# Packing the routed rows by halves of 128: 35 tiles a part instead of 40

**Trace summary.** How to read it: one execution, slowest core, us unless ns; L and a number is a source line. 1 busy time by engine, 2 the same in 40 slices (tenths; PEclk the granted TensorE clock), 3 DMA queues, 4 the chain that set the end, 5 groups by cost and what they waited for, 6 DMA issues and landing times.

```text
span 741.4 us, 19125 instructions
## 1 busy us (share of the span) xinstructions
PE 638.6 (86%) x6890; PEld 548.7 (74%) x6890; DVE 598.8 (81%) x1185; ACT 446.6 (60%) x867; POOL 428.3 (58%) x333
## 2 busy tenths in 40 slices
PE   6579579989958887789999999898999999999960
PEld 4356456766636657678999999798999999998950
DVE  4499589998985867697888888687999989999962
ACT  1032053543322455487888888786888888888840
POOL 0111012112115758788888788348888888888884
PEclk9899889999988999799999999999999999999995
DMA  8614135355443214311344444334444433221222
GB/s 301 239 44 152 50 117 195 117 168 170 132 123 98 51 47 114 88 39 42 86 126 130 119 132 124 97 109 107 124 130 126 125 93 86 63 62 51 65 63 56
DMA packets 108138, 80.87 MB, mean 109 GB/s; under 512 B 20173, under 2 KB 103437, under 8 KB 107792
## 3 DMA queue, kind: packets, MB, share of 16 engines
q1 hardware_dynamic: 87568, 62.96, 28.0%
q0 software_dynamic: 20480, 16.68, 9.2%
HBM read 41.98 MB, written 37.36 MB: 107 GB/s over the span
## 4 chain that ended last, share of the span: by engine, by line
POOL 39%; PE 25%; issue 15%; DVE 13%; ACT 3%; DMA 3%; SPq 0%; POOLq 0%; DVEq 0%; ACTq 0%
POOL x_slots L448 21%; POOL w L457 17%; PE pre_ps L586 2%; PE y_ps L516 2%; DVE flow L979 2%; PE y_ps L654 2%; PE y_ps L655 2%; PE y_ps L656 2%; PE pre_ps L640 2%; PE pre_ps L642 2%; PE pre_ps L641 2%; DVE st L944 1%; PE pre_ps L551 1%; DVE flow L1004 1%; PE xp_ps L577 1%
## 5 line engine op out<-in xcount | busy, mean ns | idle before, releaser
L813 ACT ACTIVATE flow<-pre_ps,b,down 128x256 f32<-128x256 f32 (+1 forms) x576 | 277.3, 561 | 36.4 <-PE pre_ps L642 14.3
L457 POOL DMA_INDIRECT w<-y_slots,pos x128 | 203.7, 1592 | 57.4 <-issue 38.4
L654 PE MATMUL y_ps<-whi,flow 128*128 (+1 forms) x1152 | 208.8, 224 | 7.8 <-DVE flow L1170 7.7
L448 POOL DMA_INDIRECT x_slots<-w,pos x128 | 183.1, 1431 | 50.2 <-issue 50.2
L656 PE MATMUL y_ps<-whi,flow 128*128 (+1 forms) x1152 | 207.3, 222 | 0.0
L655 PE MATMUL y_ps<-wlo,flow 128*128 (+1 forms) x1152 | 207.2, 222 | 0.0
L1170 DVE SCALAR_TENSOR_TENSOR flow<-flow,up 128x1024 f16<-128x1024 f32 (+1 forms) x144 | 182.2, 1265 | 0.5
L1163 DVE TENSOR_SCALAR flow<-flow,up 128x1024 f16<-128x1024 f32 (+1 forms) x144 | 119.2, 828 | 53.8 <-ACT flow L813 29.3
L654 PEld LDWEIGHTS y_ps<-whi,flow 128*128 128x128 f16 (+1 forms) x1152 | 135.2, 117 | 14.2 <-DVE flow L1170 6.3
L655 PEld LDWEIGHTS y_ps<-wlo,flow 128*128 128x128 f16 (+1 forms) x1152 | 135.5, 118 | 0.9
L656 PEld LDWEIGHTS y_ps<-whi,flow 128*128 128x128 f16 (+1 forms) x1152 | 135.6, 118 | 0.0
(11 more groups left out here) (159 smaller groups left out, 1103.2 us busy)
## 6 DMA issues: line engine op xcount, KB each, us to landing
x_slots<-zeros SPq DMA_DIRECT2D x40, 256.0 KB, 5.3
xr_in<-x_slots SPq DMA_DIRECT2D x80, 128.0 KB
y_slots<-flow SPq DMA_DIRECT2D x80, 128.0 KB, 2.6
flow<-in_x SPq DMA_DIRECT2D x12, 750.0 KB, 6.7
w<-in_rw SPq DMA_DIRECT2D x2, 2048.0 KB, 9.0
x_tok<-xsplit SPq DMA_DIRECT2D x16, 250.0 KB
w<-x_tok SPq DMA_DIRECT2D x2, 2000.0 KB
out<-h_all SPq DMA_DIRECT2D x16, 250.0 KB
```

The costliest lines, as they stand in the source:

```text
L448: nc.gpsimd.indirect_dma_start(x_slots[h], bass.IndirectOffsetOnAxis(ap=pos[0:T, b, k:k + 1], axis=0), rows_all[0:T, b, :], None).then_inc ...
L457: nc.gpsimd.indirect_dma_start(gat[0:T, g % GBUF, b, k, :], None, y_slots[h], bass.IndirectOffsetOnAxis(ap=pos[0:T, g * GROUP + b, k:k + 1 ...
L654: nc.tensor.matmul(dsts[t], h, hi, start=first and f == 0, stop=False)
L813: last = nc.scalar.activation(gel[:, par, f * TILE:f * TILE + n], pre_ps[:, par, f // 2, (f % 2) * TILE:(f % 2) * TILE + n], ACT.Gelu, bia ...
```

**Timings so far.**

- median of 3 runs: 748.13 us (745.5 to 748.63)
- the profiled execution: its time, its span: 743.18 us, 741.4 us
- PE, DVE, ACT, POOL busy in the span: 86%, 81%, 60%, 58%
- chain that ended last: POOL, PE, issue, DVE: 39%, 25%, 15%, 13%
- of it the scatters (L448), the gathers (L457): 21%, 17%

**Computes.**

```python
t = x.reshape(-1, 128)                     # 8000 tokens
shared = sum of 2 shared experts, each: gelu(t @ sw1.T + sb1) @ sw2.T + sb2
probs = softmax(t @ gate_w.T + gate_b)     # 8 routed experts
top_v, top_i = top_k(probs, 2)
routed = sum over the 2 choices: top_v * (gelu(t @ rw1[i].T + rb1[i]) @ rw2[i].T + rb2[i])
out = h + shared + routed                  # hidden width 512
```

**Patch.** A tile of 256 slots is two halves of 128. For each part, the slots of an expert are now filled in halves: an expert with an odd number of halves puts its last half into one of up to four mixed tiles, which come first in the part; the pairs of halves fill the tiles behind them, one expert a tile. That makes 35 tiles a part, 70 in all and 35 pairs of routed tiles. The first four tiles of each part are always treated as mixed: two experts' numbers are loaded, the up products and the activation run in halves of 128 columns, and the output's bias is added a half at a time. The boundary between the parts now falls inside the pair 17: tile 34 is the last of part 0, tile 35 the first of part 1. The routing has more small steps on VectorE (`route_slots`, `tile_table`). The diff, cut to its core:

```diff
@@ -31,13 +31,14 @@
 SUB = TILE // P
 PART_GROUPS = (8, 8)
 PART_B = [n * GROUP for n in PART_GROUPS]
-PART_TILES = [(n * T * TOP + E * (TILE - 1)) // TILE for n in PART_B]
-PART_TILES = [n + n % 2 for n in PART_TILES]
+PART_HALVES = [(n * T * TOP + E * (P - 1)) // P for n in PART_B]
+PART_TILES = [-(-n // SUB) for n in PART_HALVES]
+MIXED = E // SUB
 MAXB = max(PART_B)
 PTILES = max(PART_TILES)
 NTILES = sum(PART_TILES)
 SLOTS = NTILES * TILE
...
-CLEAR = 2 * TILE
+CLEAR = 5 * TILE
...
+        def part_of(u):
+            return (0, u) if u < PART_TILES[0] else (1, u - PART_TILES[0])
+
+        def is_mixed(u):
+            return part_of(u)[1] < MIXED
+
+        def experts_of(engine, u):
+
+            if is_mixed(u):
+                h, m = part_of(u)
+                return load_values(engine, mixed_ex[0:1, h, m, :])
+            return load_values(engine, tile_ex[0:1, u:u + 1]) * SUB
+
+        def experts_of_two(engine, u):
+            if is_mixed(u) or is_mixed(u + 1):
+                return [experts_of(engine, u), experts_of(engine, u + 1)]
+            return [[e] * SUB for e in load_values(engine, tile_ex[0:1, u:u + 2])]
...
             def slot_rows(slots, n, par):
-                h = 0 if n * 2 < PART_TILES[0] else 1
-                return slots[h][bass.ds((n * 2 + par - h * PART_TILES[0]) * TILE, TILE), :].rearrange("(s p) n -> p s n", p=P)
+                h, local = part_of(n * 2 + par)
+                return slots[h][bass.ds(local * TILE, TILE), :].rearrange("(s p) n -> p s n", p=P)
...
             wait_scattered(0)
             for n in range(NTILES // 2 + 3):
-                if n == PART_TILES[0] // 2:
-                    wait_scattered(1)
                 for par in range(2):
+                    if n * 2 + par == PART_TILES[0]:
+                        wait_scattered(1)
...
-                eng.wait_ge(s_yst[par], 16 * PART_TILES[0] // 2)
+                eng.wait_ge(s_yst[par], 16 * ((PART_TILES[0] + 1 - par) // 2))
...
-            def unit_up(u, par, x_hi, x_lo, n, col):
+            def unit_up(u, par, x_hi, x_lo, n, cols):
 
                 done(eng, s_gelu, u - 1)
+                m = n // len(cols)
                 for f in range(FC):
-                    dst = pre_ps[:, par, f // 2, (f % 2) * TILE:(f % 2) * TILE + n]
-                    hi, lo = part(0, 0, col, f), part(1, 0, col, f)
-                    nc.tensor.matmul(dst, hi, x_hi, start=True, stop=False)
-                    nc.tensor.matmul(dst, hi, x_lo, start=False, stop=False)
-                    last = nc.tensor.matmul(dst, lo, x_hi, start=False, stop=True)
+                    for t, col in enumerate(cols):
+                        dst = pre_ps[:, par, f // 2, (f % 2) * TILE + t * m:(f % 2) * TILE + (t + 1) * m]
+                        xh, xl = x_hi[:, t * m:(t + 1) * m], x_lo[:, t * m:(t + 1) * m]
+                        hi, lo = part(0, 0, col, f), part(1, 0, col, f)
+                        nc.tensor.matmul(dst, hi, xh, start=True, stop=False)
+                        nc.tensor.matmul(dst, hi, xl, start=False, stop=False)
+                        last = nc.tensor.matmul(dst, lo, xh, start=False, stop=True)
...
-                        hi, lo = part(0, 1, col, f), part(1, 1, col, f)
+                        hi, lo = part(0, 1, cols[t], f), part(1, 1, cols[t], f)
...
-            def gelu(u, par, n, col):
+            def gelu(u, par, n, cols):
 
                 done(eng, s_hlo, u - 1)
+                m = n // len(cols)
                 for f in range(FC):
                     if f % 2 == 0:
                         done(eng, s_pre[f // 2], u + 1)
-                    last = nc.scalar.activation(gel[:, par, f * TILE:f * TILE + n],
-                                                pre_ps[:, par, f // 2, (f % 2) * TILE:(f % 2) * TILE + n], ACT.Gelu,
-                                                bias=b1[:, bass.ds(col + f, 1)], scale=down[:, 0:1])
+                    for t, col in enumerate(cols):
+                        last = nc.scalar.activation(gel[:, par, f * TILE + t * m:f * TILE + (t + 1) * m],
+                                                    pre_ps[:, par, f // 2, (f % 2) * TILE + t * m:(f % 2) * TILE + (t + 1) * m], ACT.Gelu,
+                                                    bias=b1[:, bass.ds(col + f, 1)], scale=down[:, 0:1])
...
-                link_r(nc.vector.tensor_reduce(te[0:T, 1], full, X, ALU.add))
+                link_r(nc.vector.tensor_reduce(te[0:T, 0], full, X, ALU.add))
+                link_r(nc.vector.tensor_reduce(te[0:T, 1], full.rearrange("p e (n k) -> p e n k", k=SUB)[:, :, :, 1], X, ALU.add))
 
             def route_slots(h):
                 nb, b0, L, A, C, run, oh, v, m2 = of_part(h)
-                link_r(nc.vector.tensor_tensor_scan(te[0:T, 2], keep[0:T, 0, 0:E], te[0:T, 1], 0.0, ALU.mult, ALU.add))
-                link_r(nc.vector.tensor_tensor(te[0:T, 3], te[0:T, 2], te[0:T, 1], ALU.subtract))
-                link_r(nc.vector.scalar_tensor_tensor(A, over_b(te[0:T, 3], nb), float(TILE), A, ALU.mult, ALU.add))
+                halves, pairs, odd, odd_sum, pair_sum, start, shift = (te[0:T, n] for n in range(7))
+                filled, singles = te[0:T, 7, 0:MIXED], te[0:T, 7, MIXED:MIXED + 1]
+                link_r(nc.vector.scalar_tensor_tensor(odd, pairs, -float(SUB), halves, ALU.mult, ALU.add))
+                link_r(nc.vector.tensor_tensor_scan(odd_sum, keep[0:T, 0, 0:E], odd, 0.0, ALU.mult, ALU.add))
+                link_r(nc.vector.tensor_tensor_scan(pair_sum, keep[0:T, 0, 0:E], pairs, 0.0, ALU.mult, ALU.add))
+                link_r(nc.vector.tensor_scalar(filled, tile_ids[0:T, 0:E:SUB], odd_sum[:, E - 1:E], None, ALU.is_lt))
+                link_r(nc.vector.tensor_reduce(singles, filled, X, ALU.add))
+                link_r(nc.vector.scalar_tensor_tensor(start, pair_sum, singles, pairs, ALU.add, ALU.subtract))
+                link_r(nc.vector.scalar_tensor_tensor(shift, pairs, -float(SUB), odd_sum, ALU.mult, ALU.add))
+                link_r(nc.vector.tensor_tensor(shift, shift, odd, ALU.subtract))
+                link_r(nc.vector.scalar_tensor_tensor(shift, start, -float(SUB), shift, ALU.mult, ALU.add))
+                link_r(nc.vector.scalar_tensor_tensor(C, over_b(pairs, nb), float(TILE), A, ALU.mult, ALU.is_le))
+                link_r(nc.vector.scalar_tensor_tensor(A, over_b(start, nb), float(TILE), A, ALU.mult, ALU.add))
+                link_r(nc.vector.scalar_tensor_tensor(C, over_b(shift, nb), float(P), C, ALU.mult, ALU.mult))
+                link_r(nc.vector.tensor_tensor(A, A, C, ALU.add))
...
+            def passed_by(ends, n, at):
+                v = at[0:1, 0:n * (E - 1)].rearrange("p (n e) -> p n e", e=E - 1)
+                link_r(nc.vector.tensor_tensor(v, tile_ids[0:1, 0:n].rearrange("p (n e) -> p n e", e=1).to_broadcast([1, n, E - 1]),
+                                               ends.rearrange("p (n e) -> p n e", n=1).to_broadcast([1, n, E - 1]), ALU.is_ge))
+                return v
+
             def tile_table(h):
                 tiles, t0 = PART_TILES[h], sum(PART_TILES[:h])
-                passed = cmp[0:1, 0:tiles * (E - 1)].rearrange("p (n e) -> p n e", e=E - 1)
-                link_r(nc.vector.tensor_tensor(passed, tile_ids[0:1, 0:tiles].rearrange("p (n e) -> p n e", e=1).to_broadcast([1, tiles, E - 1]),
-                                               te[0:1, 2, 0:E - 1].rearrange("p (n e) -> p n e", n=1).to_broadcast([1, tiles, E - 1]), ALU.is_ge))
+                pairs, odd_sum, start, end = (te[0:1, n] for n in (1, 3, 5, 8))
+                by_single, valid, second = (single_ex[:, n] for n in range(3))
+                link_r(nc.vector.tensor_tensor(end, start, pairs, ALU.add))
+                passed = passed_by(end[:, 0:E - 1], tiles, cmp)
                 link_r(nc.vector.tensor_reduce(tile_exf[:, 0:tiles], passed, X, ALU.add))
-                by_pair = tile_exf[:, 0:tiles].rearrange("p (n k) -> p n k", k=2)
-                for lo, hi, row, k in ((0, 2, 2, 0), (2, 3, 1, 1), (3, 4, 0, 0)):
-                    row += t0 // 2
-                    last = nc.vector.tensor_copy(tile_ex[:, row:row + tiles // 2, lo:hi], by_pair[:, :, k:k + hi - lo])
-                    if lo < 3:
-                        link_r(last)
-                last.then_inc(s_tiles, 1)
-
-            link_r(nc.vector.memset(tile_ex[:], 0))
+                passed = passed_by(odd_sum[:, 0:E - 1], E, cmp)
+                link_r(nc.vector.tensor_reduce(by_single, passed, X, ALU.add))
+                link_r(nc.vector.tensor_scalar(valid, tile_ids[0:1, 0:E], odd_sum[:, E - 1:E], None, ALU.is_lt))
+                link_r(nc.vector.tensor_tensor(by_single, by_single, valid, ALU.mult))
+                link_r(nc.vector.tensor_tensor(second.rearrange("p (m s) -> p m s", s=SUB), by_single.rearrange("p (m s) -> p m s", s=SUB),
```

(111 more changed lines are left out.)

**After the run.** The edit cost 0.66% of the run time.

The changed kernel took 752.23 us (median of 7 runs, 750.52 to 756.50) beside 748.13 for the kernel before on the same chip: a ratio of 1.0066 (95% interval 1.0034 to 1.0098), 0.7% or some 5 us slower. The profiled execution took 751.52 us, its span is 749.5. The two profiled executions lie 8.3 us apart, more than the medians, because the one of before happened to fall 5 us under its median; so the traces are compared by stretches, and the sizes come from the timed runs.

A forecast was written before the change was run, and what follows sets the result against it. GpSimd's scatters and gathers were taken as the bound; about 3 us of routing and 1 or 2 us of mixed tiles, against 2 or 3 us of faster issue, summed to +2 us: 750 us, range 743 to 757.

The forecast's parts named there:

- The routing, forecast at about 3 us: On the path ahead of the scatters: the first part's routing adds some eight short steps and three of at most 0.42 us.
- The dropped tiles, forecast at nothing: Ten tiles of about 2.87 us go: the first part's five end at a wait, the second's five help nothing on the path.
- the mixed tiles, forecast at 1 or 2 us: Mixed tiles behind TensorE's wait for the last scatter add 1 or 2 us to the path.
- GpSimd bounds the kernel, not the tiles: GpSimd's 128 scatters and 128 gathers stay; gathers take 241.2 us, and the first still starts near 490 us.
- the five tiles dropped from the second part: After the boundary between parts: they give 14 us back, but to no one who is on the path.
- VectorE's stall at the first combine: First combine stands one tile, not six, behind the first part's last tile: stall grows from 3.17 to about 17 us.
- GpSimd's feared wait for the second part's stores at its 64th gather: Second part's last store may come behind the 64th gather, at 610 us, put at a tie; waiting 8 us gives 757 us.
- TensorE reaches the second part some 14 us earlier and waits for the same last scatter: At the boundary, the first part's five dropped tiles end at this wait, so the first gather starts near 490 us again.
- the price of a tile: In the tile loop, a tile is taken at about 2.87 us, two at 504.17 - 498.42 us, from the kernel before.
- Scatters may issue a little faster while the other engines stand still: On GpSimd, scatters and gathers may issue a little faster, some 2 or 3 us, against the added routing and mixed tiles.

**Why the prediction was right, and which step of it was wrong.**

The forecast was no change that matters, about 750 us, with 2 us to the slow side; 752.23 us came out, a ratio of 1.0066 or some 5 us. The number came near partly by luck, because two effects of some 7 us, which the forecast put at nothing and at 1 or 2 us, cancelled.

**The main cause: the longer routing and the mixed tiles cost more than the ten dropped tiles bring.** Four kernels, each one step from the last and each timed against the kernel before on the same chip, lead from before to after. The longer routing, added alone to the kernel before, made the ratio 1.0064 (1.0037 to 1.0092). With 35 tiles a part in place of 40, none of them treated as mixed (the second expert of a mixed tile left out), and still one register load of four neighbours a step, it was 0.9968 (0.9937 to 0.9999). Treating the first four tiles of each part as mixed made it 1.0054 (1.0020 to 1.0089). The change itself, which loads in two, stands at 1.0066 (1.0034 to 1.0098). So the routing costs 0.64% and the mixed tiles 0.86%, the dropped tiles bring 0.96%, and the second load makes no difference beyond the noise. These sizes belong to this order of steps.

**The routing, forecast at about 3 us: right within the noise.** 0.64% of 747 us is some 4.8 us, with an interval of 2.8 to 6.9. VectorE works on it ahead of the first part's scatters and of the first routed tile, 4.0 us longer in the change. It was not taken out of the changed kernel; that it costs the same there, where the first part's last store and not the last scatter sets the gathers, is argued and not shown. The change also clears the slots by 14 DMAs of 640 KB instead of 40 of 256; no run took that apart.

**The dropped tiles, forecast at nothing, and the mixed tiles, forecast at 1 or 2 us: both mis-sized, and they cancel.** Ten tiles of 2.87 us are 28.7 us of work, of which 0.96%, some 7 us, reached the end. Where they arise stays open: in the traces of the two kernels compared, the gathers start at 498.5 us with 40 tiles and at 500.3 with 35. Treating tiles as mixed cost 0.86% with one load of four neighbours and 0.97% with two loads (0.9969 against 1.0066), 6 to 7 us. It is not ScalarE's activation in half width: with that in full width the ratio stayed at 1.0079. TensorE's queue is what is left; that was argued, not shown.

**"GpSimd bounds the kernel, not the tiles": right from the first gather on, wrong ahead of it.** The gathers took 241.1 us after and 241.2 before, but after the change the first part's tiles set their start. In these two traces the five tiles dropped from the second part gave nothing to the end, as forecast. VectorE's stall at the first combine was forecast at 17 us and measured 13.41; GpSimd's feared wait for the second part's stores at its 64th gather did not come (it waited for stores once, ahead of its first gather).

**"TensorE reaches the second part some 14 us earlier and waits for the same last scatter": wrong.** It did not wait for that scatter at all; the first part's last store set the gathers, at 498.2 us instead of 490.0. The step that failed is the price of a tile, taken over from before: pairs took 6.27 us instead of 5.74. The cause is a second register load a step on TensorE's queue: splitting the one load of the kernel before in two, alone, made its pairs the same and its ratio 1.0136. With one load of four neighbours in the change the forecast wait did come, 10.1 us with mixed tiles and 15.5 without. The Trainium skill's "DMA: Bandwidth & Descriptors" (Latency and other measured facts) gives a `tensor_load` a floor of about 600 ns. The traces do not agree: the load of four neighbours took 0.33 us (median of 11, 400 to 460 us) and left no gap, and loads of two took 0.55 us each (median of 19), with pairs 6.27 - 5.74 = 0.53 us longer.

**"Scatters may issue a little faster while the other engines stand still": the direction was right, and the size and consequence were not seen.** The forecast counted on 2 or 3 us. Scatters came every 1.59 us instead of 1.91 beside 19 tiles in 60 us instead of 21, and it was 239.2 us from the first of the 128 scatters to the last instead of 247.4. With two loads in the kernel before, which changes only the pairs, 37 were issued in 60 us instead of 30. This is why giving the change its single load back did not help: with pairs of 5.74 us and 21 tiles in 60 us the last scatter moved from 466.4 to 477.2 us, TensorE waited 10.1 us for it, and the ratio was 1.0054 (1.0020 to 1.0089). The Trainium skill's "SBUF — State Buffer" (SBUF: two separate sides) states that a DMA issued from GpSimd's queue has its descriptors written by GpSimd, which is locked out of a port that it shares with VectorE while certain VectorE instructions run. The trace agrees so far: a scatter took 1.19 us when VectorE stood and up to 1.99 us when it ran, and three scatters in turn ended 0.35 to 1.06 us after an instruction on a 128x1024 tile that they overlapped. No run took one of these instructions away, so that they hold the scatter up is inferred.

**What to carry to other kernels.**

When a denser layout saves work on engines that are not the bound, price first what it adds to the computation of indices that stands ahead of a serial chain of DMA issues: here 17 small steps a part cost 0.64%, two thirds of the 0.96% that ten tiles fewer brought, and the special treatment of eight tiles, at 0.86%, took more than the rest. Count the register loads in a step of a full queue; one of four neighbours hid behind the matmuls, two of two did not. And where GpSimd issues while VectorE works, a faster tile loop slows the issue: look which of the two ends last before making either faster.

**What the runs showed of the hardware.**

A register load of four neighbouring numbers on TensorE's queue took 0.33 us (median) and left no gap between the matmuls. Loads of two numbers took 0.55 us each, two of them a pair, and pairs grew by 0.53 us; one load of four numbers in two places took 1.10 us and left a gap of about 0.5 us. And GpSimd's pace of issuing indirect DMAs followed VectorE's rhythm: 30 or 31 in 60 us beside 21 tiles, 35 to 37 beside 19 or 20, and one every 1.49 us (1.19 and 0.30 of issue) with VectorE idle.
